# The burst of attention scores in another order: 384 wide first, 128 wide mixed with 512 wide, 256 wide last

## The chip, the core and the metric

The kernel runs on one core of one Trainium2 chip. The metric is the device time of the whole launch in microseconds (us). Before the change its median is 423.59 us over 3 runs (423.05 to 423.85).

## The reference

The input is a residual stream x of 4 sequences of 512 positions with 128 features (float32). Three blocks follow each other:

```python
x = x + 0.5 * ffn(layernorm(x))
x = x + attn(layernorm(x))
x = x + 0.5 * ffn(layernorm(x))

def ffn(x):            # 8 experts, each owns fixed rows, 2 slices of 128
    x = layernorm(x) @ attn_w + attn_b + x
    h = gelu(x_e @ w1[e] + b1[e]);  y = h @ w2[e] + b2[e]
    return gelu(y @ next_w + next_b)

def attn(x):           # 16 heads of 64 features, causal
    x = layernorm(x)
    q, k, v = x @ W_q + b_q, x @ W_k + b_k, x @ W_v + b_v      # per head
    s = where(causal, q @ k.T / 8, -inf)
    return softmax(s) @ v @ W_o + b_o
```

## The kernel before

The feed-forward blocks stand at the start and the end. Between them the attention runs as 32 steps, one for each sequence b and pair of heads p; g = 8 b + p counts them. Each engine has its own program written out by hand, and each works strictly in the order of its program; semaphores join them. A step of TensorE (`step` at L987) is, in this order:

- **The burst of scores.** For each block of 128 query rows the causal mask leaves 128, 256, 384 or 512 keys. A chunk is one such block for one of the two heads, so a step has CPP = 8 chunks, numbered s = 0 to 7; `QI_OF` (L83) says which block the chunks 2i and 2i+1 are, one for each head. A chunk is three products (q_lo with k_hi, q_hi with k_lo, q_hi with k_hi), added up in one PSUM bank (`scores`, L935). Head 0 has its 64 features in partitions 0 to 63, head 1 in 64 to 127, and `scores` issues each product for head 0 and then for head 1. The products of a step are 24 matmuls with 64 rows each. The order is 128, 256, 512, 384 wide. `CHUNK_BANK` (L250) gives the bank: the 128 and the 256 wide chunk of a head share one of banks 1 and 2 (the narrow at column 256, `FIRST_AT`), the 512 wide are in banks 3 and 4 (SCORE[2], SCORE[3]), the 384 wide in banks 5 and 6 (PT[0], PT[1]).
- `times_v` (L962): transposed probabilities of step g-2 times v, 16 matmuls, in column halves of 64, one for each head.
- The projections of k and q for step g+1 (`project_qk`, three products of 512 columns each, L804 to L806) into banks 2 and 1, with the first transposes of step g-1 between them, a projection of v where one is due, and the other transposes of step g-1 (`transposes`, L950; chunks k = 0 to 5 of them go to banks 5, 6, 3, 4, 5, 6). In six steps a part of the output projection (L983) comes last.

The banks of the scores are those of the transposes, so TensorE waits before it overwrites them: for k = 2 and 3 of step g-2 before the 512 wide chunks, for k = 4 (read by VectorE) and k = 5 (read by ScalarE) before the 384 wide ones. Both of these last reads stand at the very start of a step in their engines' programs.

VectorE (`step`, L727): copy k = 4 of step g-2 out of PSUM (`evac_pt`), then `mask_max` (L694) for the eight chunks in order (add the mask, write to SBUF, take the row's extreme), with `reciprocals(g, ., 0)` before the eighth; this one waits for the first four exponentials. After it come the other copies out of PSUM, parts of the next layernorm, the second `reciprocals`, and `qk_low` for k and q. A chunk's mask waits on `s_full`, which counts finished chunks; the 128 wide one waits for the 256 wide one of its head, since they share a bank. In steps 4 and 8 `x_low` (L635) is added at the end, ahead of the next step's first copy. In steps 0 and 1 `qk_low` stands right behind the masks, and in step 0 two residual additions (L626) ahead of it.

ScalarE (`step`, L522): copy k = 5, eight exponentials (`exp_chunk`, L506), the copy of z, `qk_high` for k and q (L489), copies k = 1 and 3. In steps 0 and 1 `qk_high` stands behind the fifth exponential. GpSimd (`step`, L394) multiplies the chunks by the reciprocals, four chunks behind each of the two `reciprocals`.

Of the kernel before, what the change touches and what calls it, by code (L numbers as in the profile page):

```python
# [20 lines left out]
P = 128  # L21
# [5 lines left out]
def macaron_kernel(nc, resid, W_q, W_k, W_v, W_o, b_q, b_k, b_v, b_o, aln_w, aln_b,  # L27
                   ln_g, ln_b, attn_w, attn_b, w1, b1, w2, b2, next_w, next_b, out):
    B, S, D = resid.shape
    H, _, DH = W_q.shape  # L30
# [8 lines left out]
    CPP = 2 * TB  # L39
# [40 lines left out]
    ZSLOTS = NP + 1  # L80


    QI_OF = (0, 1, 3, 2)  # L83


    NORMS = [(0, 0), (0, 2), (0, 1), (0, 3), (1, 0), (1, 2), (1, 1), (1, 3), (2, 0), (2, 2), (2, 1), (2, 3)]
# [26 lines left out]
    with ExitStack() as ctx:  # L113
# [44 lines left out]
        q_hi = sb("q_hi", [P, 2, S], F32R)  # L158
        q_lo = sb("q_lo", [P, 2, S], F32R)
        k_hi = sb("k_hi", [P, 2, S], F32R)  # L160
        k_lo = sb("k_lo", [P, 2, S], F32R)
# [85 lines left out]
        ZT = banks[7]  # L247
        Q_BANK = SCORE[0]
        K_BANK = SCORE[1]
        CHUNK_BANK = [SCORE[0], SCORE[1], SCORE[0], SCORE[1], SCORE[2], SCORE[3], PT[0], PT[1]]  # L250
        FIRST_AT = 2 * P
        T_BANK = [PT[0], PT[1], SCORE[2], SCORE[3], PT[0], PT[1]]
        T_BANK_LAST = [PT[0], PT[1], PT[0], PT[1], PT[0], PT[1]]
# [305 lines left out]
        def _(dve):  # L559
# [134 lines left out]
            def mask_max(b, p, s):  # L694

                g = b * NP + p
                qi, h = QI_OF[s // 2], s % 2
                w = P * (qi + 1)
                dve.wait_ge(s_full, g * CPP + (s + 3 if qi == 0 else s + 1))
                at = FIRST_AT if qi == 0 else 0  # L700
                src = CHUNK_BANK[s][:, at:at + w]
                dve.tensor_tensor_reduce(prob[:, p % 2, h, Q_AT[qi]:Q_AT[qi] + w], src,  # L702
                                         mask[:, S - w:S], -SCALE, BIG, ALU.add, ALU.min,
                                         neg_max[:, p % 2, s:s + 1]).then_inc(s_masked, 1)
# [22 lines left out]
            def step(b, p):  # L727
                g = b * NP + p
                nxt, par = (p + 1) % NP, (p + 1) % 2
                if g >= 2:  # L730
                    evac_pt(*before(b, p, 2), 4)
                if g == NP + 2:
                    dve.wait_ge(bo_added, NT)
                if b >= 1 and p in (2, 3):
                    add_out(b - 1, p - 2)
                if g in (4, 8):
                    dve.wait_ge(xin_full, 2 + g // 4)
                    x_affine(1 if g == 4 else 3, ZT).then_inc(xin_ready, 1)
                for s in range(CPP - 1):
                    mask_max(b, p, s)  # L740
                reciprocals(g, p % 2, 0)
                mask_max(b, p, CPP - 1)
                if g == 0:
                    residual(0, 1)
                if g >= 2 and has_v(g - 1):
                    evac_v(v_place(g - 1)[1], v_place(g - 1)[0], g)
                if g < 2:
                    qk_low(g * 2 + 3, k_lo, k_hi, par, C_BK + nxt, K_BANK)
                    qk_low(g * 2 + 4, q_lo, q_hi, par, C_BQ + nxt, Q_BANK)
                    evac_v(2 * g, 0, g)  # L750
                    evac_first_v(g)
                if g == 0:
                    dve.wait_ge(resid_done, B)
                norm = norm_work(g)
                if norm:
                    n, nb, stage = norm
                    if stage == 0:
                        if b >= 1:
                            dve.wait_ge(out_added, 2 * b)
                        norm_stats(n, nb)  # L760
                    if stage == 1:
                        norm_once(n, nb)
                    if stage == 2:
                        norm_twice(n, nb)
                if g >= 1:
                    evac_pt(*before(b, p, 1), 0)
                reciprocals(g, p % 2, 1)
                if 1 < g < G - 1:
                    qk_low(g * 2 + 3, k_lo, k_hi, par, C_BK + nxt, K_BANK)
                    qk_low(g * 2 + 4, q_lo, q_hi, par, C_BQ + nxt, Q_BANK)  # L770
                if g >= 1:
                    evac_pt(*before(b, p, 1), 2)
                if g in (4, 8):
                    x_low(1 if g == 4 else 3, 2 + g // 4)
# [26 lines left out]
        def _(pe):  # L801
# [130 lines left out]
                split_matmul(bank[:], wproj_hi[:, which, cols], wproj_lo[:, which, cols],  # L932
                             x_hi, x_lo).then_inc(kq_full, 1)

            def scores(p, s):  # L935


                qi = QI_OF[s // 2]
                w = P * (qi + 1)
                q = slice(qi * P, (qi + 1) * P)  # L940
                at = FIRST_AT if qi == 0 else 0
                for n, (a, c) in enumerate(((q_lo, k_hi), (q_hi, k_lo), (q_hi, k_hi))):
                    for h in range(2):
                        rows = slice(h * DH, (h + 1) * DH)
                        ins = pe.matmul(CHUNK_BANK[s + h][:, at:at + w], a[rows, p % 2, q], c[rows, p % 2, 0:w],  # L945
                                        start=(n == 0), stop=(n == 2))
                        if n == 2:
                            ins.then_inc(s_full, 1)

            def transposes(b, p, k):  # L950

# [35 lines left out]
            def step(b, p):  # L987
                nb, nxt = (b, p + 1) if p + 1 < NP else (b + 1, 0)
                g = b * NP + p

                pe.wait_ge(kq_ready, g * 2 + 2)
                scores(p, 0)
                scores(p, 2)
                if g == 1:
                    pe.wait_ge(s_masked, CPP)
                if g >= 2:
                    for e in range(2):
                        pe.wait_ge(pt_evac[e], (g - 2) * 3 + 2)
                scores(p, 4)
                if g >= 2:  # L1000
                    for e in range(2):
                        pe.wait_ge(pt_evac[e], (g - 2) * 3 + 3)
                scores(p, 6)

                if g == 2:
                    pe.wait_ge(v_first_read, 2)
                if g in (4, 8):
                    pe.wait_ge(xin_ready, 2 + g // 4)
                if b >= 1 and p in (2, 3):
                    pe.wait_ge(out_added, b * 2 + p - 3)  # L1010
                if g >= 2:
                    times_v(*before(b, p, 2))

                if g == 0:
                    back(0, 1)
                pe.wait_ge(s_masked, g * CPP + 4)
                if g < G - 1:
                    project_qk(nb, nxt, 1, K_BANK)
                if g == 1:
                    project_qk(nb, nxt, 0, Q_BANK)  # L1020
                if g >= 1:
                    pe.wait_ge(s_masked, g * CPP + 7)
                    transposes(*before(b, p, 1), 0)
                if g < G - 1 and g != 1:
                    project_qk(nb, nxt, 0, Q_BANK)
                if g >= 1:
                    pe.wait_ge(s_masked, g * CPP + CPP)
                    transposes(*before(b, p, 1), 1)
                if g == 0:
                    pe.wait_ge(resid_done, B)  # L1030
                    pe.wait_ge(xcur_in, 32)
                if has_v(g):
                    if p == 5:
                        pe.wait_ge(xcur_in, (b + 2) * 32)
                    if g < 2:
                        if g == 1:
                            pe.wait_ge(misc_free, 1)
                        project_v(2 * g, 0).then_inc(misc_full, 1)
                        if g == 1:
                            pe.wait_ge(v_first_read, 1)  # L1040
                        project_v(2 * g + 1, 0, ZT).then_inc(v_first_full, 1)
                    else:
                        pe.wait_ge(misc_free, g + 1)
                        project_v(v_place(g)[1], v_place(g)[0]).then_inc(misc_full, 1)
                if g >= 1:
                    transposes(*before(b, p, 1), 2)
                    transposes(*before(b, p, 1), 3)
                    for k in (4, 5):
                        pe.wait_ge(pt_evac[k % 2], (g - 1) * 3 + 1)
                        transposes(*before(b, p, 1), k)  # L1050
                if g == 1:
                    pe.wait_ge(misc_free, 2)
                    project_v(v_place(1)[1], v_place(1)[0]).then_inc(misc_full, 1)
                if b >= 1 and p in (1, 2):
                    pe.wait_ge(z_ready, b * NP + p - 1)
                    out_proj(b - 1, (0, 1) if p == 1 else (2, 3), ZT).then_inc(out_full, 1)
                if g in (3, 7):
                    nb = 1 if g == 3 else 3
                    pe.wait_ge(normed_twice, TB * (norm_of(1, nb) + 1))
                    pe.wait_ge(z_ready, g - 1)  # L1060
                    transpose_tiles(ZT, lambda t: x_norm2[:, nb * TB + t, :]).then_inc(xin_full, 1)
# [55 lines left out]
```

## Time and profile before

| | |
|---|---|
| median of 3 runs | 423.59 us |
| the profiled execution's own time | 422.74 us |
| its span, first to last instruction | 420.9 us |
| busy: TensorE / weight loads / VectorE / ScalarE / GpSimd | 402.2 / 307.0 / 300.5 / 296.3 / 210.4 us |
| score matmuls (three lines of the costliest groups, 256 each) | 45.2, 41.8, 41.7 us |
| idle of VectorE before masks, put down to the scores | 13.1 us |
| share of the chain that ended last, by engine | TensorE 86%, VectorE 7%, ScalarE 5% |

Busy time of a matmul counts from when it is recorded as started to its modelled end, and neighbours overlap; so the distance between starts says how long one holds the array. PE is TensorE's matmuls, PEld its weight loads, DVE VectorE, ACT ScalarE, POOL GpSimd. In a step of the timeline a count of x2 is the matmul of head 0 and that of head 1.

### The profile page before, as it was taken

How to read it: one execution, taken by the hardware profiler on the slowest of the kernel's cores; microseconds unless marked ns; L12 is line 12 of the kernel's file. 1: busy time of each engine (PE TensorE's matmuls, PEld its weight loads, DVE VectorE, ACT ScalarE, POOL GpSimd, SP SyncE). 2: the span in 40 equal slices, each digit the busy share in tenths (PEclk: the TensorE clock that was granted, in tenths of full speed). 3: DMA queues.
4: the chain of work that ended last, by engine and by line, in shares of the span. 5: the costliest groups of instructions: out<-in, count | busy, mean ns of one | idle time of the engine just before them, and what ended most of it. 6: DMA issues, size and time to landing. Idle time of an engine off the chain costs nothing.

```text
span 420.9 us, 8244 instructions
## 1 busy us (share of the span) xinstructions
PE 402.2 (96%) x2865; PEld 307.0 (73%) x2865; DVE 300.5 (71%) x1010; ACT 296.3 (70%) x815; POOL 210.4 (50%) x298
## 2 busy tenths in 40 slices
PE   2899987999999999999999999999999999999995
PEld 1687865776777778777678876777777776779783
DVE  5786488888988856998885588788766998454211
ACT  2475686788888855887885588888765889724462
POOL 5262227675776634767564555666643865511000
PEclk9999998999999999999999999999999999999999
DMA  8971520001000000010000001000000000001511
GB/s 232 252 224 64 160 90 2 2 2 51 2 2 0 2 2 1 2 51 0 2 3 0 2 2 51 2 2 0 2 2 0 2 2 2 0 2 50 150 50 51
DMA packets 24084, 15.95 MB, mean 38 GB/s; under 512 B 7086, under 2 KB 20844, under 8 KB 24044
## 3 DMA queue, kind: packets, MB, share of 16 engines
q1 hardware_dynamic: 23334, 15.10, 13.1%
q8 instruction: 23, 0.38, 0.4%
q10 hardware_dynamic: 710, 0.34, 0.3%
q14 instruction: 17, 0.14, 0.1%
HBM read 12.29 MB, written 1.05 MB: 32 GB/s over the span
## 4 chain that ended last, share of the span: by engine, by line
PE 86%; DVE 7%; ACT 5%; DMA 1%; issue 0%; POOL 0%; DVEq 0%
PE bank L974 16%; PE bank L958 15%; PE bank L945 14%; PE bank L983 7%; PE bank L862 7%; PE bank L873 7%; PE bank L804 6%; PE bank L805 5%; PE bank L806 5%; ACT prob L506 3%; PE bank L811 3%; PE bank L848 2%; PE bank L906 2%; DVE prob L702 1%; DVE probT L718 1%; DMA x_res<-in_L_attn_resid_stream 1%
## 5 line engine op out<-in xcount | busy, mean ns | idle before, releaser
L391 POOL TENSOR_TENSOR prob<-prob,row_rec 128x128 f32<-128x128 f32 (+3 forms) x256 | 177.2, 724 | 132.8 <-DVE row_rec L709 132.6
L506 ACT ACTIVATE prob<-prob,neg_max 128x128 f32<-128x128 f32 (+3 forms) x256 | 140.2, 549 | 52.0 <-DVE neg_max L702 52.0
L702 DVE CUSTOM_DVE_ANT_0 prob<-bank,mask 128x128 f32<-128x128 f32 (+3 forms) x256 | 109.3, 483 | 13.5 <-PE bank L945 13.1
L958 PE MATMUL bank<-ident,prob 128*128 128x128 f32 x640 | 86.4, 275 | 2.5 <-DVE probT L718 2.1
L958 PEld LDWEIGHTS bank<-ident,prob 128*128 128x128 f32 x640 | 75.4, 141 | 16.0 <-DVE probT L718 2.7
L974 PE MATMUL bank<-probT,v_sb 128*64 128x256 f32 (+3 forms) x512 | 76.0, 439 | 0.0
L718 DVE COPY probT<-bank 128x512 f32<-128x512 f32 (+1 forms) x96 | 56.4, 595 | 24.2 <-PE bank L958 21.8
L974 PEld LDWEIGHTS bank<-probT,v_sb 128*64 128x64 f32 x512 | 33.9, 136 | 42.8 <-issue 38.2
L516 ACT COPY probT<-bank 128x512 f32<-128x512 f32 (+1 forms) x96 | 48.4, 511 | 16.4 <-PE bank L958 14.4
L506 ACT ACTIVATION_READ_ACCUMULATOR prob<-prob,neg_max 128x1 f32 x256 | 47.9, 187 | 0.0
L945 PE MATMUL bank<-k_hi,q_lo 64*128 64x128 f32 (+3 forms) x256 | 45.2, 347 | 0.6 <-DVE probT L718 0.4
L945 PE MATMUL bank<-k_lo,q_hi 64*128 64x128 f32 (+3 forms) x256 | 41.8, 320 | 0.0
L945 PE MATMUL bank<-k_hi,q_hi 64*128 64x128 f32 (+3 forms) x256 | 41.7, 319 | 0.0
L428 ACT ACTIVATE prob<-bank,consts 128x256 f32<-128x256 f32 x64 | 26.6, 471 | 17.8 <-PE bank L862 17.3
L355 POOL TENSOR_TENSOR st_rstd<-st_var,half_pow 128x4 f32<-128x4 f32 (+1 forms) x14 | 18.0, 1292 | 37.7 <-DVE st_var L574 37.7
L804 PE MATMUL bank<-xT_hi,wproj_lo 128*128 128x512 f32 x64 | 31.3, 489 | 0.1
L862 PE MATMUL bank<-x0T,w_sb 128*128 128x256 f32 x128 | 30.0, 381 | 1.3 <-DVE x0T L618 1.3
L945 PEld LDWEIGHTS bank<-k_hi,q_lo 64*128 64x128 f32 x256 | 24.6, 186 | 9.2 <-issue 4.4
L873 PE MATMUL bank<-prob,w_sb 128*128 128x256 f32 x128 | 29.8, 379 | 0.0
L983 PE MATMUL bank<-wo,zT 128*128 128x128 f32 x256 | 29.7, 275 | 0.0
L983 PEld LDWEIGHTS bank<-wo,zT 128*128 128x128 f32 x256 | 29.2, 192 | 0.1
L640 DVE SCALAR_TENSOR_TENSOR k_lo<-bank,consts,k_hi 128x512 fp32r<-128x512 f32 x32 | 23.7, 741 | 7.5 <-ACT k_hi L489 7.4
(68 smaller groups left out, 555.4 us busy)
## 6 DMA issues: line engine op xcount, KB each, us to landing
w_sb<-in_L_ffn_w SPq DMA_DIRECT2D x32, 256.0 KB, 4.1
xcur_hi<-xT_hi SPq DMA_DIRECT2D x4, 256.0 KB, 2.3
xcur_lo<-xT_lo SPq DMA_DIRECT2D x4, 256.0 KB, 2.5
out_x<-x_res SPq DMA_DIRECT2D x4, 256.0 KB, 2.4
x_res<-in_L_attn_resid_stream SPq DMA_DIRECT2D x3, 256.0 KB, 4.5
probT<-in_L_attn_W_q SPq DMA_DIRECT2D x1, 512.0 KB, 7.6
probT<-in_L_attn_W_k SPq DMA_DIRECT2D x1, 512.0 KB, 9.2
probT<-in_L_attn_W_v SPq DMA_DIRECT2D x1, 512.0 KB, 8.2
```

The source lines that it names most:

```text
L391: pool.tensor_tensor(chunk, chunk, row_rec[:, p % 2, s:s + 1].broadcast_to([P, P * (qi + 1)]), ALU.mult).then_inc(prob_ready, 1)
L506: act.activation(chunk, chunk, ACT.Exp, bias=neg_max[:, p % 2, s:s + 1], scale=-1.0, accum_out=row_sum[:, p % 2, s:s + 1]).then_inc(exp_do ...
L516: act.copy(probT[:, p % 2, h, PT_AT[c]:PT_AT[c] + PT_WIDTH[c]], bank[:, 0:PT_WIDTH[c]]).then_inc(pt_evac[1], 1)
L702: dve.tensor_tensor_reduce(prob[:, p % 2, h, Q_AT[qi]:Q_AT[qi] + w], src, mask[:, S - w:S], -SCALE, BIG, ALU.add, ALU.min, neg_max[:, p % ...
L718: dve.tensor_copy(probT[:, p % 2, h, PT_AT[c]:PT_AT[c] + PT_WIDTH[c]], bank[:, 0:PT_WIDTH[c]]).then_inc(pt_evac[0], 1)
L804: pe.matmul(out_ap, lo_w, hi_x, start=True, stop=False)
L862: ins = pe.matmul(H_BANK[par][c // 2][:, (c % 2) * 256:(c % 2) * 256 + 256].rearrange("p (m t) -> p m t", m=MB), w1_sb[:, e % NW, c * P:(c ...
L873: ins = pe.matmul(Y_BANK[par][:, 0:MB * P], w2_sb[:, e % NW, c, :], hT[:, par, c, :], start=(c == 0), stop=(c == FC - 1))
L945: ins = pe.matmul(CHUNK_BANK[s + h][:, at:at + w], a[rows, p % 2, q], c[rows, p % 2, 0:w], start=(n == 0), stop=(n == 2))
L958: ins = pe.transpose(bank[:, at + (qi - key) * P:at + (qi - key + 1) * P], prob[:, p % 2, h, Q_AT[qi] + key * P:Q_AT[qi] + (key + 1) * P], ...
L974: ins = pe.matmul(ZT[h * DH:(h + 1) * DH, key * P:S], v_sb[:, key, cols], probT[:, p % 2, h, PT_OF_KEY[key]:PT_OF_KEY[key] + w], start=(ke ...
L983: ins = pe.matmul(bank[:, n * P:(n + 1) * P], zT[:, (b * NP + p) % ZSLOTS, t * P:(t + 1) * P], wo[:, p, :], start=(p == 0), stop=(p == NP ...
```

## The change

The order of blocks becomes 384, 512, 128, 256 wide. The 384 wide chunks are s = 0 and 1 (banks 1, 2), the 512 wide s = 2 and 3 (banks 3, 4), the 128 wide s = 4 and 5 and the 256 wide s = 6 and 7 (banks 5, 6, each pair sharing a bank as before). The 384 wide and the 256 wide chunks are still issued head by head in pairs of one width. The 512 and 128 wide ones are issued together: for each of the three products, the 512 wide of head 0, the 128 wide of head 1, the 512 wide of head 1, the 128 wide of head 0. `FULL_AT` gives the count of `s_full` that each mask waits for. All eight masks now stand ahead of the first `reciprocals`. The wait for k = 5 stands ahead of the first 128 wide matmul of head 1 and the one for k = 4 ahead of that of head 0. The projection of k waits for two masked chunks instead of four.

```diff
-    QI_OF = (0, 1, 3, 2)
+    QI_OF = (2, 3, 0, 1)
-        CHUNK_BANK = [SCORE[0], SCORE[1], SCORE[0], SCORE[1], SCORE[2], SCORE[3], PT[0], PT[1]]
+        CHUNK_BANK = [SCORE[0], SCORE[1], SCORE[2], SCORE[3], PT[0], PT[1], PT[0], PT[1]]
+        FULL_AT = (1, 2, 3, 5, 7, 8, 7, 8)
...
-                dve.wait_ge(s_full, g * CPP + (s + 3 if qi == 0 else s + 1))
+                dve.wait_ge(s_full, g * CPP + FULL_AT[s])
...
-                for s in range(CPP - 1):
+                for s in range(CPP):
                     mask_max(b, p, s)
                 reciprocals(g, p % 2, 0)
-                mask_max(b, p, CPP - 1)
...
+            def score_product(p, s, n, h):
                 qi = QI_OF[s // 2]
                 w = P * (qi + 1)
+                a, c = ((q_lo, k_hi), (q_hi, k_lo), (q_hi, k_hi))[n]
+                rows = slice(h * DH, (h + 1) * DH)
                 at = FIRST_AT if qi == 0 else 0
+                ins = pe.matmul(CHUNK_BANK[s + h][:, at:at + w], a[rows, p % 2, qi * P:(qi + 1) * P],
+                                c[rows, p % 2, 0:w], start=(n == 0), stop=(n == 2))
+                if n == 2:
+                    ins.then_inc(s_full, 1)
+
+            def scores(p, s):
+                for n in range(3):
                     for h in range(2):
+                        score_product(p, s, n, h)
+
+            def wide_and_narrow_scores(g, p):
+                for n in range(3):
+                    for s, h in ((2, 0), (4, 1), (2, 1), (4, 0)):
+                        if n == 0 and s == 4 and g >= 2:
+                            pe.wait_ge(pt_evac[h], (g - 2) * 3 + 3)
+                        score_product(p, s, n, h)
...
                 scores(p, 0)
-                scores(p, 2)
                 if g == 1:
                     pe.wait_ge(s_masked, CPP)
                 if g >= 2:
                     for e in range(2):
                         pe.wait_ge(pt_evac[e], (g - 2) * 3 + 2)
-                scores(p, 4)
-                if g >= 2:
-                    for e in range(2):
-                        pe.wait_ge(pt_evac[e], (g - 2) * 3 + 3)
+                wide_and_narrow_scores(g, p)
                 scores(p, 6)
...
-                pe.wait_ge(s_masked, g * CPP + 4)
+                pe.wait_ge(s_masked, g * CPP + 2)
```

## Rows read from the trace of the kernel before

**Rows 1.** Busy time by stretch: start:end, length, busy us (instructions) of each engine, clock, DMA.

```profile
70.90:74.20 3.30, 3.30 (x15) 2.55 (x17) 0.95 (x2) 0.37 (x1) 3.27 (x4) 0.50 0.01 2
...
171.62:180.50 8.88, 8.88 (x70) 6.58 (x69) 8.47 (x29) 7.53 (x23) 7.05 (x10) 1.00 0.01 3
```

**Rows 2.** Timeline of TensorE's matmuls, steps 10 and 11: start, us, what, count.

```profile
162.75 0.33 PE L945 MATMUL bank<-k_hi,q_lo 64*128 64x128 f32 x2
162.91 0.28 PE L945 MATMUL bank<-k_lo,q_hi 64*128 64x128 f32 x2
...
163.13 0.33 PE L945 MATMUL bank<-k_hi,q_lo 64*128 64x256 f32 x2
...
163.54 0.40 PE L945 MATMUL bank<-k_hi,q_lo 64*128 64x512 f32 x2
163.77 0.40 PE L945 MATMUL bank<-k_lo,q_hi 64*128 64x512 f32 x2
...
164.23 0.34 PE L945 MATMUL bank<-k_hi,q_lo 64*128 64x384 f32 x2
164.41 0.34 PE L945 MATMUL bank<-k_lo,q_hi 64*128 64x384 f32 x2
...
167.16 0.50 PE L804 MATMUL bank<-xT_hi,wproj_lo 128*128 128x512 f32 x1
167.50 0.40 PE L805 MATMUL bank<-xT_lo,wproj_hi 128*128 128x512 f32 x1
```

**Rows 3.** Timeline of TensorE's weight loads in the burst of step 11.

```profile
162.85 0.19 PEld L945 LDWEIGHTS bank<-k_lo,q_hi 64*128 64x128 f32 x2
...
163.77 0.20 PEld L945 LDWEIGHTS bank<-k_hi,q_hi 64*128 64x128 f32 x2
...
164.86 0.20 PEld L974 LDWEIGHTS bank<-probT,v_sb 128*64 128x64 f32 x4 [0.25 <-issue]
```

**Rows 4.** Groups of instructions by form, 120 to 300 us: count, busy us, mean ns.

```profile
L506 ACT ACTIVATE prob<-prob,neg_max 128x512 f32<-128x512 f32 x38 | 26.8, 706 | 0.0
...
L506 ACT ACTIVATE prob<-prob,neg_max 128x384 f32<-128x384 f32 x38 | 22.8, 601 | 0.0
...
L702 DVE CUSTOM_DVE_ANT_0 prob<-bank,mask 128x384 f32<-128x384 f32 x38 | 20.5, 540 | 0.0
...
L506 ACT ACTIVATE prob<-prob,neg_max 128x256 f32<-128x256 f32 x38 | 18.7, 493 | 0.0
...
L506 ACT ACTIVATE prob<-prob,neg_max 128x128 f32<-128x128 f32 x38 | 15.0, 395 | 31.5 <-DVE neg_max L702 31.5
...
L702 DVE CUSTOM_DVE_ANT_0 prob<-bank,mask 128x128 f32<-128x128 f32 x38 | 9.5, 289 | 7.1 <-PE bank L945 7.0
```

**Rows 5.** Timeline of VectorE, around the burst of step 12 (it starts at 171.62).

```profile
171.14 1.07 DVE L718 COPY probT<-bank 128x256 f32<-128x256 f32 x2
172.61 0.29 DVE L702 CUSTOM_DVE_ANT_0 prob<-bank,mask 128x128 f32<-128x128 f32 x1 [0.41 <-PE bank L945]
```

**Rows 6.** The same of ScalarE.

```profile
171.08 1.03 ACT L516 COPY probT<-bank 128x512 f32<-128x512 f32 x2 [0.44 <-PE bank L958]
```

**Rows 7.** Timeline of TensorE in step 5, whose burst starts at 100.96.

```profile
102.81 0.45 PE L945 MATMUL bank<-k_hi,q_lo 64*128 64x384 f32 x2 [0.20 <-DVE probT L718]
```

**Rows 8.** The same stretch of VectorE.

```profile
102.08 0.68 DVE L718 COPY probT<-bank 128x512 f32<-128x512 f32 x1
```

**Rows 9.** Timeline of VectorE in steps 0 and 1 (51 to 76 us).

```profile
58.05 0.18 DVE L709 RECIPROCAL row_rec<-row_sum 128x4 f32<-128x4 f32 x1
...
66.02 0.75 DVE L640 SCALAR_TENSOR_TENSOR k_lo<-bank,consts,k_hi 128x512 fp32r<-128x512 f32 x1
```

**Rows 10.** The same of ScalarE.

```profile
56.16 0.39 ACT L506 ACTIVATE prob<-prob,neg_max 128x128 f32<-128x128 f32 x1
```

**Rows 11.** The same of TensorE.

```profile
59.93 0.51 PE L804 MATMUL bank<-wproj_hi,xcur_lo 128*128 128x512 f32 x1 [1.38 <-DVE x_res L626]
...
70.82 1.54 PE L958 MATMUL bank<-ident,prob 128*128 128x128 f32 x6 [2.12 <-DVE probT L718]
```

More of the change, by code:

```diff
@@ L933, in project_qk @@
                              x_hi, x_lo).then_inc(kq_full, 1)
-            def scores(p, s):
+            def score_product(p, s, n, h):
                 qi = QI_OF[s // 2]
                 w = P * (qi + 1)
-                q = slice(qi * P, (qi + 1) * P)
+                a, c = ((q_lo, k_hi), (q_hi, k_lo), (q_hi, k_hi))[n]
+                rows = slice(h * DH, (h + 1) * DH)
                 at = FIRST_AT if qi == 0 else 0
-                for n, (a, c) in enumerate(((q_lo, k_hi), (q_hi, k_lo), (q_hi, k_hi))):
-                    for h in range(2):
[L944 to L948, printed above, removed]
+                ins = pe.matmul(CHUNK_BANK[s + h][:, at:at + w], a[rows, p % 2, qi * P:(qi + 1) * P],
[4 more added lines that the diff above has]
+                for n in range(3):
+                    for h in range(2):
+                        score_product(p, s, n, h)
[5 more added lines that the diff above has]
+                        score_product(p, s, n, h)
             def transposes(b, p, k):
```

## The prediction

> **What bounds the kernel now.** I read busy time first, then the chain that ended last, then TensorE's own timeline, and only then the engines beside it. In the steady steps TensorE never rests: step 12 takes 8.88 us and its matmuls are busy for all 8.88 of them, with the clock at 2.4 GHz [rows 1]. So there what counts is how long TensorE's own instructions hold the array, and a wait counts only where it makes TensorE stand. VectorE, ScalarE and GpSimd have room in a step, and a shift of their work is free until TensorE waits for it. Steps 0 and 1 are another place: there TensorE stands for 1.38 us until the residual additions are done, and for 2.12 us until a copy of VectorE [rows 11]. There the chain runs through masks, exponentials, the high and low parts of k and q and that copy, and an order of chunks that delays this chain delays everything.
>
> **The burst itself: where narrow matmuls lose time.** Starts of equal products lie 0.23 us apart for 512 columns (163.54, 163.77) and 0.18 for 384 (164.23, 164.41) [rows 2]; head 0 and head 1 run side by side, since one product of both takes no more than the 512 columns of one projection would (167.50 follows 167.16 by 0.34, which is 0.23 and 0.11 for its load) [rows 2]. By the same rate, 0.23/512, 128 columns are 0.06. But the three 128 wide products stand from 162.75 to 163.13: 0.16 for the first and 0.11 for each of the others [rows 2]. I read it so: a weight load of 128 columns takes 0.11; it starts when the matmul before it in the same half of the array starts (in the wide part a load is recorded at 163.77, with the matmul at 163.77) [rows 2, 3]; and a matmul is recorded from the end of the one before, whether or not its weights are in. The first narrow product is then 0.11 load and 0.05 of its own, and each later start waits for a load of 0.11 behind a matmul of 0.06. A narrow matmul costs its half of the array 0.11 instead of 0.06, a wide one hides the load behind it.
>
> Before: first load 0.11, three narrow products 3 x 0.11, three of 512 columns 3 x 0.23, and the 256 and 384 wide ones, which are the same in both kernels. For the two parts in question that is 0.33 + 0.70 = 1.03 us.
>
> After: follow each half through one mixed product. Head 0 streams 512 columns (0.23), then its narrow matmul starts, and only then can the load for the next 512 start: 0.11. Period 0.34. Head 1 starts with the narrow one (0.11 until its next weights are in) and streams 512 columns (0.23). Period 0.34 again, half a beat apart. Three products: 1.03 us. The mixing hides the load of the narrow matmul, which was hidden before too, but not the load behind it, since each half holds only one set of weights in advance. So I take 0.0 us for the burst, per step, and that is the largest unknown of the sum, because no row shows two widths in the two halves at once.
>
> Bounds per step: below, if loads of the two halves share something and a lone one takes 0.055, each narrow matmul costs 0.06 and three products save 3 x 0.05 = 0.15. Against this speaks that time goes with the columns of a load: behind the burst four loads of 64 columns, two and two, end within 0.20 us, where a pair of 128 columns alone takes 0.19 [rows 3], so two at once don't slow each other. Above, if the narrow matmul can't leave its half before the wide one beside it ends, the period is 2 x 0.23 = 0.47 and three products lose 3 x 0.12 = 0.37. I stay at 0, nearest to what the rows of equal widths imply.
>
> On this upper bound the Trainium skill bears ("TensorE: Matmul & The Clock Gate", Part 3 on packing small matmuls): it says that matmuls are strictly first in, first out, in start and in end, and that their ends never change order. In this trace the pairs start and end together, so it neither agrees nor differs; if the rule also keeps the half occupied, the upper bound is what happens, and if only the completion signal is held, nothing changes. It is a rival below.
>
> **Waits that come earlier.** The burst now reaches banks 5 and 6 at its second part: after 0.11 + 3 x 0.175 = 0.64 us head 0 starts its 512 columns and head 1 needs bank 6; head 0's narrow matmul needs bank 5 at 0.64 + 0.23 = 0.87. Before, both were needed only at 1.49. In step 12 (start 171.62) ScalarE's two copies end at 172.11, that is +0.49, and VectorE's two at 172.21, +0.59 [rows 5, 6]. From a release to the start of a load I take 0.05 (in step 5, below, the copy ends at 102.76 and TensorE goes on at 102.81), so the loads can start at +0.54 and +0.64 and their weights are in at +0.65 and +0.75: 0.01 late for head 1, in time for head 0. I take 0.01 in some 22 steps, 0.2 us in all; between 0 and 0.05 each (0 to 1.1). In the six steps behind an output projection both copies are long done.
>
> Steps 5 and 9 are different: x_low stands ahead of the copy. In step 5 (start 100.96) that copy runs from 102.08 for 0.68, to +1.80, and TensorE stood 0.20 idle ahead of the 384 wide chunks and started them at 102.81, +1.85 instead of +1.49 [rows 7, 8]. With the load then exposed this costs 0.47 today. Now the same signal is awaited with much more work behind it: head 0's narrow matmul (0.11 for its load, 0.11 until the next weights), two more mixed products (2 x 0.34), and the 256 wide part (3 x 0.12), 1.25 us, against 0.11 + 3 x 0.175 = 0.63 before. The difference is 0.62, twice: 1.2 us. TensorE does nothing else meanwhile, as its program is in order, and the copy itself doesn't move, because ScalarE's exponentials end when they did (next part).
>
> **Masks and exponentials.** The first mask starts when the 384 wide chunk is done, 0.64 + 0.08 = +0.72, instead of +0.99 (172.61 [rows 5]; before, load, three narrow and three 256 wide products end at about +0.91, and the mask follows by 0.08), and takes 0.25 longer (540 against 289 ns [rows 4]). So the first exponential starts at the same time within 0.02, the eight sum to the same, and every later consumer in a steady step is where it was. `reciprocals` now waits for the wide exponentials: the fourth ends 2 x 0.60 + 2 x 0.71 = 2.62 us behind the first's start, about +3.95, and VectorE has masked all eight by +4.1, so it doesn't stand. GpSimd gets wide chunks first and narrow last and ends earlier; that is hidden, as TensorE asks for them only in the next step. The wait on two masked chunks instead of four is for work that comes 4.4 us into the step: nothing either way.
>
> **Steps 0 and 1.** In step 0 ScalarE starts its exponentials at 56.16 in both kernels [rows 10], because of work ahead of it. The first four are then 2 x 395 + 2 x 493 ns and end at about 57.93; `reciprocals` starts at 58.05 [rows 4, 9]. Now they are 2 x 601 + 2 x 706 and end at 58.79: `reciprocals` at 58.91. The eighth mask, which stood between it and the residual additions (0.45), is now ahead of it, so these start 0.86 - 0.45 = 0.4 later, and TensorE, which waits for them at 59.93 [rows 11], too: +0.4. In step 1 VectorE comes 0.4 late to the first mask, of which 0.1 is made up since the chunk is ready earlier (+0.3); the first mask is 0.25 longer; and `qk_high` stands behind five exponentials, 2 x 601 + 2 x 706 + 395 = 3009 ns instead of 2 x 395 + 2 x 493 + 706 = 2482, 0.53 more [rows 4]. k_lo, at 66.02 [rows 9], comes 0.3 + 0.25 + 0.53 = 1.1 later. Everything up to the copy that TensorE awaits at 70.82 [rows 11] stands behind it on VectorE in order. Term: 1.1 us. Behind this stall the clock is at 1.2 GHz from about 70.9 to 74.2 [rows 1]. If it comes back at the same time although work resumes 1.1 later, half of that, 0.55, is given back; if the longer stall costs another such stretch, 1.65 us more is lost. I take 0, and keep both ends.
>
> In the last step or two TensorE waits for other engines anyway, so I count nothing there.
>
> **The sum.** 0.0 (burst) + 0.2 (early waits) + 1.2 (steps 5 and 9) + 1.1 (steps 0 and 1) = +2.5 us. The profiled execution goes from 422.74 to 425.2 us, its span from 420.9 to 423.4. The median of the runs is 0.85 above the profiled one, so I expect a median of 423.59 + 2.5 = 426.1 us, 0.6% slower. This case's own range, with the ends of the clock and of the early waits, is 425 to 429.
>
> **Rivals.**
> 1. *The narrow loads are hidden after all.* 0.15 us in each of some 30 steps in which TensorE sets the pace is 4.6 us gained; with the 2.5 of the other terms 423.59 - 4.6 + 2.5 = 421.5 us. It decides as soon as a mixed product takes under 0.32 us instead of 0.34, since 30 x 3 x 0.028 is 2.5. For it: a lone load in one half was never seen here. Against: the evidence of the 64-column loads. Chance 0.16.
> 2. *A narrow matmul holds its half until the wide one ends.* 0.37 x 31 = 11.5 us lost, with the other terms 437.6 us. Sign: mixed products 0.47 apart. No row speaks for it. Chance 0.13.
> 3. *The stalls come smaller.* The two ends partly cancel: the burst saves some hundredths through the half beat between the heads, the clock gives back 0.55, the copies of steps 5 and 9 come a little earlier. Then it is within 0.2%, about 423.6. Chance 0.09.
>
> The forecast keeps 0.62.
>
> **How the numbers follow.** A change of 0.2% (0.85 us) is about what a measurement of this kernel can tell from none. Slower by more: the forecast and rival 2, 0.75. Within: rival 3, 0.09. Faster: rival 1, 0.16. The range leaves out rival 2 and little of the rest: 421.0 to 430.0.
>
> **What would show it.** In TensorE's timeline of a steady step, the mixed products 0.34 us apart and the burst still 2.1 us from its first load to `times_v` (0.32 or less: rival 1; 0.47: rival 2). Steady steps of 8.88 or 8.89 us. In steps 5 and 9 an idle stretch of TensorE ahead of a 128 wide matmul of about 0.9 us. k_lo of step 1 at 67.1 and the stalled transposes at 71.9. VectorE's first mask at +0.72 and the first exponential unmoved. Wrong would be the whole if steady steps change by more than 0.05 us.

## The result: 435.06 us, 2.9% slower

The changed kernel has a median of 435.06 us (432.8 to 435.82, 6 runs) against 423.31 us (422.9 to 423.85, 6 runs) of the kernel before; the ratio is 1.0288, with a 95% interval of 1.0261 to 1.0315. The direction was forecast, the size was not: 2.5 us were expected and 11.75 came, and the time lies outside the range of 421 to 430. It lies near the 437.6 us of rival 2 (a narrow matmul holds its half of the array), but not for that reason, as the next part shows. Leaving out two runs at a mean granted clock of 0.66 (586.01 us of the kernel before, 579.5 of e1), the runs of one kernel lie up to 3 us apart by that clock: the kernel before takes 420.4 to 420.9 us at 0.999 and 422.3 to 423.9 at 0.994 or 0.995, the changed one 432.8 at 1.000 and 434.7 to 435.8 at 0.991 to 0.996.

Of the page of the changed kernel, the lines that answer to the table of before: span, busy time, chain, and VectorE's idle time before the masks.

```profile
span 433.6 us, 8214 instructions
PE 407.1 (94%) x2865; PEld 315.0 (73%) x2865; DVE 314.1 (72%) x1010; ACT 297.3 (69%) x815; POOL 209.6 (48%) x298
PE 70%; DVE 23%; ACT 5%; DMA 1%; issue 0%; POOL 0%; DVEq 0%
L703 DVE CUSTOM_DVE_ANT_0 prob<-bank,mask 128x384 f32<-128x384 f32 (+3 forms) x256 | 108.8, 487 | 7.8 <-PE bank L942 7.2
```

TensorE's work hardly grew (402.2 to 407.1), nor did ScalarE's (296.3 to 297.3), and GpSimd's did not (210.4 to 209.6). VectorE is busy for 13.6 us more (300.5 to 314.1), although it executes the same 1010 instructions, and its share of the last chain rose from 7% to 23%. So some instructions of VectorE take longer.

**The burst is as forecast.** TensorE's timeline in step 16 of the changed kernel (start and duration in us, what, count; a row of several instructions shows one of their shapes, so each x4 is two matmuls of 512 columns and two of 128):

```profile
216.07 0.44 PE L942 MATMUL bank<-k_hi,q_lo 64*128 64x384 f32 x2
...
216.70 0.51 PE L942 MATMUL bank<-k_hi,q_lo 64*128 64x512 f32 x4
216.99 0.55 PE L942 MATMUL bank<-k_lo,q_hi 64*128 64x512 f32 x4
217.34 0.56 PE L942 MATMUL bank<-k_hi,q_hi 64*128 64x512 f32 x4
217.69 0.33 PE L942 MATMUL bank<-k_hi,q_lo 64*128 64x256 f32 x2
...
218.19 0.65 PE L985 MATMUL bank<-probT,v_sb 128*64 128x512 f32 x2
```

The mixed products follow each other by 0.35 us (216.99, 217.34, 217.69), where the lane-by-lane working gave 0.34 and rival 2 needed 0.47; only the first is shorter, 0.29 (216.70 to 216.99), and the 256 wide part that follows is longer (217.69 to 218.19). From its first matmul to `times_v` the burst takes 2.12 us (216.07 to 218.19), in the kernel before 2.12 too (171.62 to 173.74):

```profile
171.62 0.33 PE L945 MATMUL bank<-k_hi,q_lo 64*128 64x128 f32 x2
...
173.74 2.37 PE L974 MATMUL bank<-probT,v_sb 128*64 128x512 f32 x16
```

Steady steps went from 8.88 to 8.90 us. So within the burst, mixing a narrow matmul with a wide one gains nothing and costs 0.02 us at most.

**Where the time went.** The starts of the bursts in both traces give each step's length:

| steps | before, us | changed, us | difference in sum |
|---|---|---|---|
| 2, 6, 12, 13, 28, 29 | 9.19, 8.87, 8.88, 8.88, 8.88, 8.59 | 10.18, 10.24, 10.24, 10.24, 10.24, 10.24 | 8.1 |
| 11, 27 | 8.88, 8.88 | 9.18, 9.18 | 0.6 |
| 0, 1 | 7.57, 12.06 | 8.20, 12.43 | 1.0 |
| 5, 9 | 9.35, 12.93 | 9.81, 13.26 | 0.8 |
| the other 19 | | | 1.1 |

That is 11.6 us; 1 us more of the difference between the two profiled executions (12.7 us) stands ahead of the first burst, which no edit touches (the kernel of experiment e1 starts it 0.4 us earlier than the kernel before). In step 2 the difference of 0.99 is too small: the kernel before has a stretch with the clock at 1.2 GHz in its burst, and without it the step takes 8.89 us (e5 below). The six steps of the first line are those in which VectorE scales 512 rows for a layernorm (`norm_once`, `norm_twice`), four instructions of 128 columns from SBUF to SBUF. Step 12 of the changed kernel, busy time by stretch (start:end, length, busy us and instructions of TensorE, its loads, VectorE, ScalarE, GpSimd, then clock and DMA):

```profile
177.64:187.88 10.24, 9.34 (x69) 6.77 (x69) 10.20 (x29) 7.75 (x23) 7.23 (x10) 1.00 0.13 47
...
216.07:224.97 8.90, 8.90 (x72) 6.81 (x71) 7.32 (x25) 7.54 (x23) 5.47 (x9) 1.00 0.01 2
```

and VectorE's, GpSimd's and TensorE's own timelines in the same step:

```profile
181.99 0.66 DVE L688 TENSOR_TENSOR v_sb<-bank,bv_row 128x512 f32<-128x512 f32 x1
182.57 3.28 DVE L583 TENSOR_SCALAR x_norm<-x_res,mean_var,st_rstd 128x128 f32<-128x128 f32 x4
185.77 0.68 DVE L719 COPY probT<-bank 128x512 f32<-128x512 f32 x1
...
182.15 3.61 POOL L392 TENSOR_TENSOR prob<-prob,row_rec 128x384 f32<-128x384 f32 x4 [2.17 <-DVE row_rec L710]
...
186.50 0.87 PE L969 MATMUL bank<-ident,prob 128*128 128x128 f32 x6 [0.39 <-DVE probT L719]
187.88 0.44 PE L942 MATMUL bank<-k_hi,q_lo 64*128 64x384 f32 x2 [0.51 <-DVE q_lo L641]
```

The reader is to see three things. Four scalings take 3.28 us; in the kernel before they took 1.60. They stand inside GpSimd's four wide multiplications (two of 384 columns, two of 512), 182.15 to 185.76, and end with them. And VectorE, busy for 10.20 of 10.24 us, is now what TensorE waits for, twice. In the kernel before this step had VectorE at 8.47 of 8.88 [rows 1]: only 0.4 us of room. The same stretch of the kernel before:

```profile
175.68 1.90 POOL L391 TENSOR_TENSOR prob<-prob,row_rec 128x128 f32<-128x128 f32 x4 [0.47 <-DVE row_rec L709]
...
176.57 1.60 DVE L582 TENSOR_SCALAR x_norm<-x_res,mean_var,st_rstd 128x128 f32<-128x128 f32 x4
```

There the four multiplications behind the first reciprocals were narrow and over at 177.58, so only the first two scalings met one (they take 0.52 and 0.65 us, the other two 0.33). How a meeting goes is seen instruction by instruction in the changed kernel:

```profile
184.72 1.04 POOL L392 TENSOR_TENSOR prob<-prob,row_rec 128x512 f32<-128x512 f32 x1
...
184.77 1.08 DVE L583 TENSOR_SCALAR x_norm<-x_res,mean_var,st_rstd 128x128 f32<-128x128 f32 x1
```

GpSimd's instruction begins 0.05 us earlier and ends at 185.76; the scaling, which takes 0.33 us where it meets none, ends at 185.85, 0.09 behind it. So a scaling that meets a multiplication lasts until that one ends. The first of the four comes in the middle of one and takes 0.50 us; each of the others comes right behind the start of the next and takes its full length, 0.87 us at 384 columns and 1.08 at 512. Beside the scalings GpSimd is not slowed: its multiplications take 0.83 and 1.04 us with them and without.

On this the Trainium skill bears ("SBUF — State Buffer", section "Who interferes with whom"): VectorE and GpSimd share one pair of SBUF ports as an exclusive lock; a VectorE instruction of the kind of this scaling (`tensor_scalar`: one tensor, the other operands scalars) can run in a mode that takes the pair, whoever issues first holds it for its whole instruction, and the other is blocked. The trace agrees, by the 0.09 us. It agrees too in what is not slowed: the addition of v (L688, one input in PSUM) takes 0.66 us beside the same multiplications, before 0.69 beside narrow ones.

### The profile page after: what moved, and what is told of

It reads as the page before. It is cut to its first block, busy times and chain, and to the rows that moved or that the text cites. A ratio compares the mean times of both kernels' runs of the same rounds, so it can differ in the third digit from the quotient of the medians.

```text
span 433.6 us, 8214 instructions
## 1 busy us (share of the span) xinstructions
PE 407.1 (94%) x2865; PEld 315.0 (73%) x2865; DVE 314.1 (72%) x1010; ACT 297.3 (69%) x815; POOL 209.6 (48%) x298
## 4 chain that ended last, share of the span: by engine, by line
PE 70%; DVE 23%; ACT 5%; DMA 1%; issue 0%; POOL 0%; DVEq 0%
PE bank L942 13%; PE bank L985 11%; PE bank L969 10%; PE bank L994 7%; PE bank L862 6%; PE bank L873 6%; DVE prob L703 6%; PE bank L804 4%; DVE x_norm L591 3%; PE bank L806 3%; ACT prob L507 3%; PE bank L805 3%; PE bank L811 2%; DVE probT L719 2%; PE bank L848 2%; DVE q_lo L641 2%
## 5 line engine op out<-in xcount | busy, mean ns | idle before, releaser
L392 POOL TENSOR_TENSOR prob<-prob,row_rec 128x384 f32<-128x384 f32 (+3 forms) x256 | 176.4, 725 | 145.3 <-DVE row_rec L710 145.3
L507 ACT ACTIVATE prob<-prob,neg_max 128x384 f32<-128x384 f32 (+3 forms) x256 | 140.8, 553 | 59.7 <-DVE neg_max L703 59.7
L703 DVE CUSTOM_DVE_ANT_0 prob<-bank,mask 128x384 f32<-128x384 f32 (+3 forms) x256 | 108.8, 487 | 7.8 <-PE bank L942 7.2
L942 PE MATMUL bank<-k_hi,q_lo 64*128 64x512 f32 (+3 forms) x256 | 44.2, 354 | 4.4 <-DVE q_lo L641 3.5
L942 PEld LDWEIGHTS bank<-k_hi,q_lo 64*128 64x128 f32 x256 | 30.9, 188 | 13.6 <-DVE q_lo L641 6.9
L942 PE MATMUL bank<-k_lo,q_hi 64*128 64x512 f32 (+3 forms) x256 | 40.4, 326 | 0.0
L942 PE MATMUL bank<-k_hi,q_hi 64*128 64x512 f32 (+3 forms) x256 | 39.6, 322 | 0.0
```

What stands on the lines that cost most here:

```text
L392: pool.tensor_tensor(chunk, chunk, row_rec[:, p % 2, s:s + 1].broadcast_to([P, P * (qi + 1)]), ALU.mult).then_inc(prob_ready, 1)
L507: act.activation(chunk, chunk, ACT.Exp, bias=neg_max[:, p % 2, s:s + 1], scale=-1.0, accum_out=row_sum[:, p % 2, s:s + 1]).then_inc(exp_do ...
```

## The experiments

Theory A: the new order gives GpSimd its wide chunks first, and its multiplications lie on VectorE's scaling, which waits for each. Theory B: the mixed burst costs. Theory C: VectorE is late because masks and reciprocals stand in another order.

**e1: GpSimd later in the six steps.**

```diff
-                pool.wait_ge(rec_ready, g * 2 + (half + 1))
+                norm = norm_work(g)
+                pool.wait_ge(rec_ready, g * 2 + (2 if norm and norm[2] > 0 else half + 1))
```

> The changed kernel, but in the six steps in which VectorE scales rows for a layernorm (2, 6, 12, 13, 28, 29) GpSimd starts its multiplications only behind the second reciprocals, some 2 us after the scaling. Theory A (VectorE's SBUF-to-SBUF scaling waits for each GpSimd instruction that it meets): the four scalings fall from 3.3 us to 1.2 us together, those steps go from 10.24 to about 8.9 us, and the total falls by about 8 us, to 427. Rival B (a narrow matmul holds its half of the array, or the mixed burst costs in another way): the burst is unchanged, the total stays at 435. Rival C (VectorE is late in those steps because the masks and the reciprocals stand in another order): the scalings may be shorter, but TensorE still waits for q_lo and the steps stay above 10 us.

Measured: four runs of 423.9 to 424.2 us at a mean granted clock of 0.999, four of 426.7 to 427.0 at 0.995, ratio to the kernel before 1.0058 (1.0034 to 1.0082). The profiled one (424.09) has no stretch at 1.2 GHz in its steps, where that of the kernel before has one behind the stall of step 1. Steps 12 and 13 by stretch:

```profile
172.01:181.05 9.04, 9.04 (x69) 6.78 (x69) 8.59 (x30) 7.33 (x22) 4.51 (x6) 1.00 0.01 3
181.05:189.95 8.90, 8.90 (x70) 6.80 (x69) 8.26 (x29) 7.53 (x23) 5.46 (x9) 1.00 0.15 57
```

and in its timeline:

```profile
176.93 1.11 DVE L584 TENSOR_SCALAR x_norm<-x_res,mean_var,st_rstd 128x128 f32<-128x128 f32 x4
...
178.88 4.33 POOL L393 TENSOR_TENSOR prob<-prob,row_rec 128x384 f32<-128x384 f32 x6 [4.53 <-DVE row_rec L711]
```

The scaling is down to 1.11 us, less than in the kernel before, TensorE is busy throughout (9.04 of 9.04, 8.90 of 8.90), and 8.4 to 8.7 us of 11.75 are back (426.9 against 435.25 at the lower clocks, 424.1 against 432.8 at the full one) with the burst, the order of chunks and VectorE's program untouched. B and C fall as causes of the loss in these steps. What is left, 3.5 to 3.9 us over the kernel before at the same clock, is about the sum of the other lines of the table, 3.5.

**e2: no mixing.** The order of blocks, banks and masks of the changed kernel, but pairs of one width.

```diff
-        FULL_AT = (1, 2, 3, 5, 7, 8, 7, 8)
+        FULL_AT = (1, 2, 3, 4, 7, 8, 7, 8)
...
-                    for s, h in ((2, 0), (4, 1), (2, 1), (4, 0)):
...
-                        score_product(p, s, n, h)
+                    for h in range(2):
+                        score_product(p, 2, n, h)
+                if g >= 2:
+                    for h in range(2):
+                        pe.wait_ge(pt_evac[h], (g - 2) * 3 + 3)
+                for n in range(3):
+                    for h in range(2):
+                        score_product(p, 4, n, h)
```

> The changed kernel with the 512 wide chunks and then the 128 wide ones issued in pairs of one width, so without mixing; the order of blocks, the banks and all masks stay. Theory A: the scaling is blocked all the same, total 433 to 435 (the banks of the copies k = 4 and 5 are needed 0.5 us later, which gives back up to 0.6 us in each of steps 5 and 9 and 0.1 in some others). Rival B: the mixing was the cost, total back near 424 to 427.

Measured: 433.36 us, 1.0247 (1.0228 to 1.0266). Step 12 and a steady step:

```profile
175.96:186.13 10.17, 9.17 (x70) 6.67 (x70) 10.17 (x29) 7.70 (x23) 7.22 (x10) 1.00 0.14 51
214.05:222.92 8.87, 8.87 (x70) 6.66 (x69) 7.31 (x25) 7.53 (x23) 5.47 (x9) 1.00 0.01 2
```

Without mixing the loss stays: 10.17 us in step 12. What mixing costs is the difference to the changed kernel, 1.7 us: 0.03 in a steady step, and the waits that it moves ahead (0.46 us in step 9, 0.17 each in steps 3, 7 and 14).

**e4: the kernel before, with GpSimd made busy.** Two 512 wide multiplications of a scratch tile behind the first four chunks of the same six steps; nothing waits for them.

```diff
+                if norm and norm[2] > 0:
+                    for _ in range(2):
...
+                        pool.tensor_tensor(scratch_out[:], scratch[:], scratch[:], ALU.mult).then_inc(extra_done, 1)
```

> The kernel before, with two extra 512 wide multiplications of a scratch tile on GpSimd in the same six steps, between the first and the second four chunks; nothing waits for them. Theory A: GpSimd is then busy from +4.1 to +8 us of the step, two more of the four scalings meet an instruction of 1 us, VectorE's scaling takes 1.4 us longer, and TensorE waits for q_lo: about 1 us in each of five or six steps, total 428 to 430. Rivals B and C: GpSimd has slack in these steps and TensorE's order is untouched, so the total stays at 423.3.

Measured: 431.99 us, 1.0214 (1.0195 to 1.0233), 9.0 us over the kernel before (422.97, measured beside it). Step 12 of it by stretch:

```profile
174.62:184.81 10.19, 9.17 (x70) 6.56 (x69) 9.78 (x28) 7.94 (x24) 8.80 (x12) 1.00 0.14 52
```

and in its timeline, VectorE and then GpSimd:

```profile
179.57 3.21 DVE L593 TENSOR_SCALAR x_norm<-x_res,mean_var,st_rstd 128x128 f32<-128x128 f32 x4
...
178.68 1.90 POOL L396 TENSOR_TENSOR prob<-prob,row_rec 128x128 f32<-128x128 f32 x4 [0.47 <-DVE row_rec L720]
180.54 2.16 POOL L409 TENSOR_TENSOR scratch_out<-scratch 128x512 f32<-128x512 f32 x2
```

Work on an engine with room, on data that nobody reads, makes the old order as slow as the new one. The loss in these steps needs nothing of the change but GpSimd's presence in that window. The size was expected too small (428 to 430): I had the last two scalings take 1.4 us more, but the block lasts until GpSimd's run ends at 182.70, 1.6 us more, and step 2 lost 1.7 us, since its burst fell into the stretch of the clock at 1.2 GHz (mean 0.62 of full speed from 71.5 to 76). That stretch came earlier in the kernel before, and step 1 is 0.84 us shorter for it; the two steps together lost 0.9.

**e8 and e6: two moves on VectorE, with GpSimd as changed and moved.** The two moves answer to the stalls of step 1 and of steps 5 and 9:

```diff
-                    if stage == 0:
+                    if stage == 0 and g > 1:
...
-                if g in (4, 8):
-                    x_low(1 if g == 4 else 3, 2 + g // 4)
+                if g == 1:
+                    norm_stats(norm[0], norm[1])
...
                     evac_pt(*before(b, p, 2), 4)
+                if g in (5, 9):
+                    x_low(1 if g == 5 else 3, 3 if g == 5 else 4)
```

e6 has GpSimd's move as well, in more steps than e1 (5, 11 and 27 besides the six):

```diff
-                pool.wait_ge(rec_ready, g * 2 + (half + 1))
+                norm = norm_work(g)
+                pool.wait_ge(rec_ready, g * 2 + (2 if norm and g > 1 else half + 1))
```

> The changed kernel with the two moves on VectorE alone (statistics of step 1 behind the copies, x_low behind the first copy in steps 5 and 9), GpSimd as changed. Theory A: the scalings stay blocked, total about 8 us over the one with all three moves, 430; the two moves are worth what they are worth in the kernel before (3.1 us) or, as the waits stand earlier in the burst, up to 4.5. A rival by which the cost sits in the early waits of steps 5 and 9 and in the head: 424 to 425.

> The changed kernel with three moves at once: GpSimd's multiplications behind the second reciprocals in every step from 2 on that works on a layernorm (11 and 27 with their statistics too), the statistics of step 1 behind the copies, x_low behind the first copy in steps 5 and 9. Theory A (only the meeting of VectorE's scaling and GpSimd cost time, the new order of chunks is worth nothing by itself): about 421, that is 1 us over the kernel before with its two moves (419.9), for the later head of steps 0 and 1. If the new order gains once its cost is gone: under 419.9. If it costs in another way too: over 423.

Measured: e8, without the move of GpSimd, 431.56 us, 1.0210 (1.0183 to 1.0237), 3.5 us less than the changed kernel, of which some 2 are the clock (three of the four runs are at 1.000, where the changed kernel took 432.8); e6, with it, 421.44 us, 0.9975 (0.9955 to 0.9994). Step 12 of e8 and of e6, each from its own trace:

```profile
173.69:183.92 10.23, 9.33 (x69) 6.76 (x69) 10.19 (x29) 7.74 (x23) 7.22 (x10) 1.00 0.13 47
```

```profile
169.60:178.50 8.90, 8.90 (x71) 6.80 (x71) 8.20 (x29) 7.54 (x23) 6.99 (x10) 1.00 0.01 3
```

That e8 stays at 431.6 and not at 424 or 425 rules out that the early waits of steps 5 and 9 and of the head are the loss. Moving GpSimd away is worth 10.1 us between these two, more than the 8 expected, since e6 also frees steps 11 and 27 (9.17 to 8.89 us) and step 5 (9.66 to 9.06), where VectorE works on a layernorm's statistics. One small scaling in each of them (128x4, L574 or L575 of the changed kernel) takes 0.91 us in the changed kernel and 0.17 in the kernel before and in e6, so it waits in the same way.

**e5: the kernel before with the same two moves.**

> The kernel before with two moves on VectorE: in step 1 the statistics of a layernorm stand behind the copies k = 0 and 2 instead of ahead of them, and in steps 5 and 9 x_low stands behind the first copy instead of ahead of it. If the two stalls are VectorE's order alone: the wait of 2.1 us in step 1 falls to about 0.7, with up to 1.7 more if the clock then stays at 2.4 GHz, and 0.47 us in each of steps 5 and 9 goes: total 423.3 - 1.4 - 0.9 = 421.0, or 419.3 with the clock. If other waits take their place: 423.3.

Measured: 419.89 us, 0.9930 (0.9910 to 0.9950): faster than both kernels, by 3.1 us against 422.97. Some 2 us of this are the clock, which is at 0.998 or more in all four runs; against the runs of the kernel before at 0.999 (420.4 to 420.9) about 1 us is left. TensorE's waits hold one of 0.7 us where 2.1 stood, and none ahead of the 384 wide chunks:

```profile
PE bank L960 <- DVE probT L718: 0.7, 1, 0.7
```

e6 has the same two moves, the new order of chunks and GpSimd's move, and stays 1.5 us behind e5 at like clocks; steps 0 and 1, which GpSimd's move leaves alone, are 0.9 of it (1 us was expected for them). So the new order gained nothing even with its collision removed. The old order with GpSimd moved as well was not run, so what that move costs or gives by itself is not known.

**e7: is a narrow product bound by its load?** The kernel before, its 128 wide products computed 256 wide (the extra columns lie in unused columns of the bank).

```diff
+                        wide = 2 * P if qi == 0 else w
-                        ins = pe.matmul(CHUNK_BANK[s + h][:, at:at + w], a[rows, p % 2, q], c[rows, p % 2, 0:w],
+                        ins = pe.matmul(CHUNK_BANK[s + h][:, at:at + wide], a[rows, p % 2, q], c[rows, p % 2, 0:wide],
```

> The kernel before, but the 128 wide score products are computed 256 columns wide (the extra columns are never read). If a narrow product is bound by its weight load of 0.11 us, 256 columns (0.12) cost 0.01 more in each of three products: burst +0.02 to 0.03, total +0.5 to 1 us. If it is bound by its columns, each costs 0.06 more: burst +0.18, total +5 us.

Measured: 423.98 us, 1.0022 (1.0003 to 1.0040), 1.0 us over the kernel before (422.93, measured beside it). The start of the burst of step 12:

```profile
171.41 0.39 PE L946 MATMUL bank<-k_hi,q_lo 64*128 64x256 f32 x2
171.63 0.28 PE L946 MATMUL bank<-k_lo,q_hi 64*128 64x256 f32 x2
171.75 0.28 PE L946 MATMUL bank<-k_hi,q_hi 64*128 64x256 f32 x2
171.87 0.28 PE L946 MATMUL bank<-k_hi,q_lo 64*128 64x256 f32 x2
```

Twice the columns, and products 0.12 apart instead of 0.11; the 128 and 256 wide chunks together take 0.82 us (171.41 to 172.23) instead of 0.80, the step 8.90 instead of 8.88. So the columns of a 128 wide product are not what it costs. A load of 0.11 explains this and the period of 0.35 of the mixed products; some other floor of 0.11 for each product in a half would look the same and was not told apart from it. With either, this order could not gain in the burst.

## Why the prediction was wrong, step by step

One step carries most of the miss: GpSimd's multiplications were taken as hidden wherever they lie, and this term was put at nothing. It cost 8.7 us, where the terms that were forecast came to 2.9 together instead of 2.5. The others follow in the order of the prediction.

- *What bounds the kernel*: right for the steady steps. The sentence that VectorE has room in a step is the one that failed. It was read off the idle times of all steps and off TensorE's 8.88 of 8.88; the very row quoted for that, step 12, shows VectorE at 8.47 of 8.88 [rows 1], and a plain step has 7.3. The six steps with a layernorm's scaling should have been looked at by themselves.
- *The burst, 0.0*: held. Products 0.35 apart against 0.34, steady steps +0.02 us, 0.3 to 0.4 us in all. Rival 1 (hidden loads) and rival 2 (a held half) are both refuted by the same rows. Rival 2 had nearly the measured time, which shows how little a total says about a mechanism. Whether the ends of two widths stay in order, as the Trainium skill says of all matmuls ("TensorE: Matmul & The Clock Gate", Part 3), stays open, as the ends in these records are modelled; that the half is not held is shown.
- *Masks and exponentials, GpSimd hidden*: the failed step. "GpSimd gets wide chunks first and narrow last and ends earlier; that is hidden" looked only at who waits for GpSimd's results. Its time of work moved as well: from 1.9 us behind the first reciprocals to 3.6, right beside the scaling that follows them on VectorE. Each scaling was costed at its old duration. This term was 0 and measured 8.1 us in six steps (e1 and e4 show the cause), plus 0.6 in steps 11 and 27. No term and no rival had it. Even the trace of before held the sign: the first two scalings, 0.52 and 0.65 us beside a multiplication, the last two 0.33 without one. Of the rest, the first mask came at +0.83 from the burst and the first exponential at +1.43 instead of +1.32, each 0.1 later than worked out. In a steady step that was free; in steps 4 and 8 it was not (below).
- *Steps 5 and 9, 1.2*: right in kind, too large: 0.46 and 0.33. TensorE stands ahead of a 128 wide matmul, as said, in step 5 at 105.78:

```profile
105.78 0.32 PE L942 MATMUL bank<-k_hi,q_lo 64*128 64x128 f32 x1 [0.42 <-DVE probT L719]
```

  but the copy ends at +1.51 of its burst, not at +1.80. That the copy would not move was the wrong part, and the reason is the same meeting with GpSimd, here as a gain. The subtraction `x_low` ahead of the copy starts at +0.19 in both kernels. Before, it began beside a 384 wide multiplication, now beside a 256 wide one, and it takes 0.3 us less (first row of before, second of the changed kernel):

```profile
101.15 1.01 DVE L635 TENSOR_TENSOR xT_lo<-xT,xT_hi 128x512 fp32r<-128x512 f32 x1
...
104.41 0.71 DVE L636 TENSOR_TENSOR xT_lo<-xT,xT_hi 128x512 fp32r<-128x512 f32 x1
```

  In e6, with GpSimd moved away, it takes 0.69 us. Those 0.3 us were no part of the prediction: 0.62 less 0.3 is the 0.33 of step 9. Step 5 has one of the slowed small scalings on top.
- *Early waits, 0.2*: mis-sized, and not all of that kind: steps 3, 4, 7, 8 and 14 lost 0.1 to 0.2 each, 0.7 together. In 3, 7 and 14, which follow a late step, VectorE comes late to copy k = 4 (it ends at +0.87), and head 0's narrow matmul waits for it. In 4 and 8 the copy is early (+0.14). There ScalarE has the cast to `xT_hi` on top and works without a pause from its first exponential to `k_hi`; k_lo, q_lo and the next burst follow from that, so the exponential's 0.1 reaches TensorE. In step 4, from its burst at 92.08 and 95.23, `k_hi` stands at +6.69 and +6.80:

```profile
98.77 0.68 ACT L489 ACTIVATE k_hi<-bank,consts 128x512 fp32r<-128x512 f32 x1
...
102.03 0.69 ACT L490 ACTIVATE k_hi<-bank,consts 128x512 fp32r<-128x512 f32 x1
```

  These two steps lose 0.1 in e2 and in e6 as well, so neither the mixing nor GpSimd does it.
- *Steps 0 and 1, 1.1*: 1.0 measured. In e1's profile, which has no stretch at 1.2 GHz there, step 0 is 0.39 us longer (0.4 worked out), k_lo comes 13.11 us behind the first burst instead of 12.07 (1.04, worked out 1.1), and the stalled transposes 0.89 later. In the changed kernel's profile the clock was low at another place (63 to 66 us, in the burst of step 1, instead of 71 to 74), so neither end of that term came, and that the table shows 1.0 as well is partly luck.

## What to carry to other kernels

Before an instruction is costed by its old duration, look at what the neighbouring engine does in that window after the change, not only at who waits for it: VectorE's SBUF-to-SBUF scaling cost up to a whole GpSimd instruction each time they met. A reordering that leaves the busy time of an engine alone can still move it onto another's. Find the tightest steps of an engine one by one; an average of 71% hid five steps (6, 12, 13, 28, 29) in which VectorE was busy for 95 to 97%. And interleaving narrow matmuls with wide ones of the other half won nothing back here: each narrow one cost its half 0.11 us, mixed or not.

## What the runs showed of the hardware

- A VectorE scaling of 128 columns takes 0.34 us alone (1.11 for four in a row, in e1) and up to 1.08 beside a 512 wide multiplication of GpSimd, ending 0.09 us behind it. Scratch data does it as well as live data (e4).
- It goes both ways: in step 5 of the kernel before, GpSimd's 384 wide multiplication that begins during VectorE's subtraction of two SBUF tensors (L635) takes 1.28 us, elsewhere 0.83.
- Matmuls of two widths in the two row halves aren't tied to each other: mixed products lie 0.35 us apart, which is 0.23 for 512 columns and 0.11 for the narrow matmul of the same half, where a held half would give 0.47.
- A narrow product of 128 columns and one of 256 cost 0.11 and 0.12 us (e7).
